# Query and key projections issued as two separate groups in the TensorE attention loop

## The edit

The four projection products become two stages of two products. The queries keep the place at the head of the step; the keys come after the scores and before the products with V. Each has its own semaphore: ScalarE's `q_high` waits for the queries, `k_high` for the keys, and GpSimd's `take_tokens`, which writes the token buffer anew, for the keys.

```diff
                 if past(g, 2):
                     pool.wait_ge(S["xv_copied"], 16 * (g - 1))
-                    pool.wait_ge(S["qk_done"], g - 1)
+                    pool.wait_ge(S["k_done"], g - 1)
...
             def q_high(g, u):
-                act.wait_ge(S["qk_done"], g + 1)
+                act.wait_ge(S["q_done"], g + 1)
...
             def k_high(g, u):
 
+                act.wait_ge(S["k_done"], g + 1)
                 if past(g, 1):
                     act.wait_ge(S["s_done"], g)
...
-            def qk(g, u):
+            def queries(g, u):
                 pe.wait_ge(S["xs_lo"], g + 1)
                 if past(g, 1):
                     pe.wait_ge(S["q_lo"], g)
+                nc.tensor.matmul(ps_q, wq_h, xs[u % 2][:, :], start=True, stop=False)
+                nc.tensor.matmul(ps_q, wq_l, xs[u % 2][:, :], start=False, stop=True).then_inc(S["q_done"], 1)
+
+            def keys(g, u):
+                if past(g, 1):
                     pe.wait_ge(S["k_lo"], g)
                 nc.tensor.matmul(ps_k, wk_h, xs[u % 2][:, :], start=True, stop=False)
-                nc.tensor.matmul(ps_k, wk_l, xs[u % 2][:, :], start=False, stop=True)
-                nc.tensor.matmul(ps_q, wq_h, xs[u % 2][:, :], start=True, stop=False)
-                nc.tensor.matmul(ps_q, wq_l, xs[u % 2][:, :], start=False, stop=True).then_inc(S["qk_done"], 1)
+                nc.tensor.matmul(ps_k, wk_l, xs[u % 2][:, :], start=False, stop=True).then_inc(S["k_done"], 1)
...
-            attn_steps([(qk, 2), (s, 3), (av, 6), (v, 4)], pe.Fori, 2)
+            attn_steps([(queries, 2), (s, 3), (keys, 2), (av, 6), (v, 4)], pe.Fori, 2)
```

More of the change, by code:

```diff
@@ L192, in swin_linattn_moe @@
         names = ("consts tables late zeroed x0 x1 w_hi split xs_hi xs_lo xv_copied k_hi k_lo q_hi q_lo qx_ready "
-                 "qk_done v_done s_done o_done v_hi v_lo sc_ready max_ready shift_ready exp_ready sum_ready rec_ready "
+                 "q_done k_done v_done s_done o_done v_hi v_lo sc_ready max_ready shift_ready exp_ready sum_ready rec_ready "
                  "norm_ready pt_ready pt_hi pt_lo px_ready o_hi o_free sbias zeros "
```

## What the kernel has to compute

```python
# shifted-window attention on 4 images of 56x56 tokens, 64 channels, 8 heads of 8, windows of 16 tokens
qkv = xt @ w1.T + b1
Q, K, V = ...                                          # per head and window
wei = jnp.einsum('bhijpe,bhijqe->bhijpq', Q, K) / scale + position_bias + masks
out = jnp.einsum('bhijpq,bhijqe->bhijpe', softmax(wei), V)
h = out @ w2.T + b2
# then: class token, layernorm + linear attention, layernorm + mixture of 8 experts (top 2)
...
```

## Where the time went without the edit

| | before |
|---|---|
| median time of three runs | 719.13 us |
| profiled execution, its time | 721.62 us |
| its span in the trace | 719.8 us |
| PE busy | 630.3 us (88%) |
| DVE busy | 599.5 us (83%) |
| POOL busy | 513.5 us (71%) |
| ACT busy | 504.3 us (70%) |
| PE, scores (L909), both parts | 139.4 us |
| PE, probabilities with V (L922) | 71.8 us |

### Its profile

The page is one execution under the profiler, slowest core; times in us unless marked ns, Lnnn a source line. Parts: engine busy times, 40 slices in busy tenths (PEclk is TensorE's granted clock), DMA queues, the critical chain, the costliest instruction groups (busy, mean ns, idle before and its releaser), DMA issues.

```text
span 719.8 us, 40430 instructions
## 1 busy us (share of the span) xinstructions
PE 630.3 (88%) x16428; PEld 483.3 (67%) x16428; DVE 599.5 (83%) x1787; ACT 504.3 (70%) x1132; POOL 513.5 (71%) x694
## 2 busy tenths in 40 slices
PE   3698999999999757756999999999999999999995
PEld 2587887888788756644666666666666666666665
DVE  3564677877978399955999999999999999999993
ACT  3665588878976244432788887888878888878884
POOL 5454467757664166632888888888888888888887
PEclk9999967757666555555999999999999999999998
DMA  6122212111200000000000000000000000000000
GB/s 177 30 68 68 68 38 69 40 45 39 63 20 15 4 1 1 0 1 1 10 10 10 8 7 13 9 7 7 7 7 15 7 7 7 7 15 7 9 10 13
DMA packets 22366, 16.97 MB, mean 24 GB/s; under 512 B 14377, under 2 KB 20010, under 8 KB 22314
## 3 DMA queue, kind: packets, MB, share of 16 engines
q1 hardware_dynamic: 22314, 16.27, 8.6%
HBM read 9.84 MB, written 3.21 MB: 18 GB/s over the span
## 4 chain that ended last, share of the span: by engine, by line
PE 34%; POOL 25%; issue 16%; DVE 14%; ACT 7%; POOLq 1%; DMA 1%; SPq 0%; ACTq 0%; DVEq 0%
POOL yc L487 12%; POOL acc L493 10%; PE ps L909 9%; PE ps L922 9%; DVE ln_n L325 4%; PE ps L893 4%; DVE hl L855 2%; POOL xt L335 2%; DVE smax L301 2%; PE ps L874 2%; ACT hh L613 2%; DVE h L735 1%; ACT ye L621 1%; ACT xa L602 1%; PE ps L876 1%
## 5 line engine op out<-in xcount | busy, mean ns | idle before, releaser
L855 DVE SCALAR_TENSOR_TENSOR hl<-ps,hh 128x512 f16<-128x512 f32 (+1 forms) x400 | 258.8, 666 | 6.1 <-ACT hh L613 2.7
L613 ACT ACTIVATE hh<-ps 128x512 f16<-128x512 f32 (+1 forms) x400 | 232.9, 587 | 37.7 <-PE ps L1046 37.2
L1061 PEld LDWEIGHTS ps<-f_h,hh 128*128 128x128 f16 x1600 | 147.4, 98 | 75.7 <-DVE hl L855 38.3
L1061 PE MATMUL ps<-f_h,hh 128*128 128x64 f16 x1600 | 181.9, 193 | 17.5 <-DVE hl L855 17.5
L1063 PE MATMUL ps<-f_h,hl 128*128 128x64 f16 x1600 | 182.0, 193 | 0.0
L1062 PE MATMUL ps<-f_l,hh 128*128 128x64 f16 x1600 | 182.0, 193 | 0.0
L1062 PEld LDWEIGHTS ps<-f_l,hh 128*128 128x128 f16 x1600 | 143.9, 98 | 19.9
L1045 PE MATMUL ps<-xa,w_h 128*128 128x512 f16 (+1 forms) x400 | 151.2, 378 | 0.0
L487 POOL TENSOR_TENSOR yc<-ye,comb 128x256 f32<-128x256 f32 (+1 forms) x200 | 130.5, 652 | 29.0 <-ACT ye L621 11.2
L1046 PE MATMUL ps<-xb,w_l 128*128 128x512 f16 (+1 forms) x400 | 150.9, 377 | 0.0
L1063 PEld LDWEIGHTS ps<-f_h,hl 128*128 128x128 f16 x1600 | 144.2, 98 | 0.0
(11 more groups left out here) (148 smaller groups left out, 1402.2 us busy)
## 6 DMA issues: line engine op xcount, KB each, us to landing
xf<-in_x SPq DMA_DIRECT2D x24, 224.0 KB, 3.7
xv<-xs SPq DMA_DIRECT2D x28, 112.0 KB, 2.0
out_dram<-acc SPq DMA_DIRECT2D x24, 128.0 KB, 2.0
stage<-in_f SPq DMA_DIRECT2D x12, 128.0 KB, 3.2
xf<-in_x SPq DMA_DIRECT2D x8, 112.0 KB, 2.7
stage<-in_fb SPq DMA_DIRECT2D x4, 128.0 KB, 3.3
late_consts<-in_late SPq DMA_DIRECT2D x1, 357.0 KB
score_tables<-in_tables SPq DMA_DIRECT2D x1, 344.0 KB, 5.4
```

The lines of the kernel that those rows point to most:

```text
L613: nc.scalar.activation(hh[e % 2][:, m, 0:n], z_src(e, m, n), ACT.Relu).then_inc(S["h_hi"], 1)
L855: nc.vector.scalar_tensor_tensor(hl[e % 2][:, m, 0:n], z_src(e, m, n), 0.0, hh[e % 2][:, m, 0:n], ALU.max, ALU.subtract).then_inc(S["h_lo" ...
L1061: nc.tensor.matmul(dst, hi, f2_h[:, f * NM + m, :], start=False, stop=False, skip_group_check=True)
```

## Forecast, written ahead of the run

The prediction took TensorE's step in the attention, set by its granted clock, as the bound. 31 us over 16 steps and about 2 us at the end gave 719 + 33 = 752 us; forecast 751 us, between 738 and 759 us.

## Timing with the edit

The changed kernel took 748.54 us (median of four runs, 747.47 to 752.12) against 719.08 us before (median of four runs). The changed kernel is 29.5 us slower, although it multiplies exactly the same matrices.

What follows compares the result with a forecast made beforehand.

Steps and rivals of the forecast that it cites:

- the attention hangs on TensorE's step: From 101 us to the attention's end, waits run almost wholly through TensorE, so its step and granted clock set the time.
- the cut stretch no longer raises the clock: Dense products ahead of the scores, cut in half, no longer bring the clock up; every step runs like the slow one.
- The size, 31 us over 16 steps: The 16 steps from 101.37 to 218.07 us go from 116.7 to 147.5 us, 31 us more.
- The step itself: Each attention step was to last 8.96 us, like the slow one beginning at 195.05 us before the change.
- The gap ahead of every second step: A 0.51 us gap of issue ahead of every second of the 16 steps, giving 9.22 us a step.
- The last scores and products with V: At the end of the attention these also become slow, adding about 2 us.
- the first groups stay as they are: First groups already run at the slow pace; ScalarE's later wait for the keys should find slack; nothing added.
- The rival: Dense products twice a step still raise the clock: slow steps lose about 1.7 us, total about 708 us; chance of faster 0.08.
- The total: Whole kernel: 719 + 33 = 752 us, forecast as 751 us, with chance 0.84 for slower.

## Review

### Why the prediction was right, and where a term was off

The main cause of the measured 29.5 us is TensorE's clock in the attention. By dense work this part means V (112 products of 128x32 weights) and the four projection products of 128x128 weights with 448 columns; the small products are the scores and the products of probabilities with V, 112 of each in a step. Before, V and the four projection products stood in one unbroken dense stretch in TensorE's order. Behind it the granted clock rose from 0.50 (1.2 GHz) to 1.00 (2.4 GHz) in 14 of 16 steps in the middle of the attention, and in these the scores took 1.87 to 2.28 us and the products with V 1.87 to 2.21 us. After, the stretch is cut by the scores, the clock stays at 0.50 in all of the 16 steps, and both the scores and the products with V take 3.1 us. Two runs show it from both sides. With the queries' two products carried out twice, so that four dense products again follow V, the changed kernel took 719.53 us in place of 748.54 us although it did more work. With only V moved away from the projections, in the kernel before, the time was 752.74 us though queries and keys were as they had been. So V with four projection products raised the clock in most steps; V with two of them, and four of them without V, did not.

The Trainium skill, page "TensorE: Matmul & The Clock Gate", section "What's actually happening", says that the throttled state is the default and that activity releases it. The trace agrees in the direction: the clock rose behind dense work. The Trainium skill, same page, section "HAM oscillation — how this bites in real kernels", ties slow matmuls to gaps in which TensorE is idle. Here the slow pace came without such gaps: after the change TensorE was busy for 143.02 of 146 us, with no gap over 0.4 us, at a clock of 0.50 throughout. The measurement decides: a TensorE that was busy almost without a break, in this order of work, did not get the fast clock.

Point by point:

- That the attention hangs on TensorE's step: right. In the 16 steps after the change TensorE waited for no other engine; its idle time was 3.0 us, ahead of every second step.
- That the cut stretch no longer raises the clock: right, at 0.50 from 101 to 247 us. It was an expectation without a run behind it; the runs with the queries doubled and with V moved bear it out.
- The size, 31 us over 16 steps: measured 29.78 us. The step itself was foreseen well, 8.95 to 8.99 us against the 8.96 us of the slow step before the change. The gap ahead of every second step was taken as 0.51 us and came to 0.35 to 0.40 us, which over eight gaps is the difference of some 1 us.
- The last scores and products with V, about 2 us: measured 1.42 us from the last step to the first product after the attention.
- That the first groups stay as they are, as ScalarE's later wait for the keys finds slack: this holds in the sum only, with a net gain of 0.66 us. Up to 101 us TensorE's waits for the keys' low part (8.7 us) went, and 2.8 us of waits for the queries' low part and 3.8 us for the spread queries came. ScalarE spreads the queries behind its work on the keys, so the slack was there in the 16 steps and not in the first groups.
- The rival, that the dense products now coming twice in a step would raise the clock as well (708 us): it did not happen in any of the 16 steps.
- The total: the terms added up to 752 us, the forecast was 751 us, and 748.54 us was measured. The two profiled executions differ by 30.5 us, the medians by 29.5 us.

That separate semaphores cost nothing was shown as well. With queries and keys issued apart in signalling but side by side in order, the kernel took 716.48 us, 0.6% less than before (0.3 to 1.0%).

What stays open is why a given step gets the fast clock and another with the same order does not. Before, the steps at 195 us and 150 us remained slow, and with the queries' products doubled those from 97 to 137 us did. The order of the work decides whether the clock can rise, and not alone whether it does.

### What to carry to other kernels

Where TensorE limits a stage of small products and the granted clock alternates between its two levels, treat the order of large and small products as part of the tuning: large products side by side can pay for the small ones behind them, and here spreading them cost 4% (748.54 us against 719.08 us). Before moving a product for the sake of latency, look in the waits whether TensorE waits for another engine at all; in the middle of the attention it waited for none (it was idle for 3.83 of 116 us before the change, with no engine behind it), so there was little to win. A busy share near 100% says nothing of the pace (143.02 of 146 us after the change, at half the clock): compare the duration of the same block of products in fast and slow steps.

### What the runs showed of the hardware

- More work can take less time: with 56 products of 448 columns added, the time fell from 748.54 to 719.53 us, since a block of 112 score products went from 3.1 to 1.87 us and a 448-column product from 0.37 to 0.19 us.
- TensorE can be busy without a break (145.98 of 146 us, with V moved) and run at the pace of the lower clock all the while, with 3.09 us for the scores.
- Before and after the change the granted clock reads 1.00 from the start of the trace until the first fast stretch has ended (some 90 us and 32 us), over slow stretches too: from 62 to 70 us before, 112 products with V took 3.10 us. With V moved it read 1.00 from 101 to 247 us while the products ran at the slow pace. Check the reading against a duration.
